# Keys and values computed once in pairs, and the gate's one-hot rows moved off VectorE

### What is the reference?

```python
xn = layernorm(x)
q, k, v = xn @ Wq + bq, ctx @ Wk + bk, ctx @ Wv + bv          # 16 heads of 16
attn = sparsemax(q_h @ k_h.T / 4)                             # rows of 77, sum 1
x = x + concat_h(attn @ v_h) @ Wo + bo
xn = layernorm(x)
logits = xn @ gate_w.T                                        # 8 experts
idx = top_k(logits + lb_bias, 2)
w = sigmoid(logits[idx]); w = w / (sum(w) + 1e-6)
moe = sum_e w_e * (relu(xn @ w1_e.T)**2 @ w2_e.T)             # all experts, weight 0 if not chosen
x = x + moe + relu(xn @ cfc.T)**2 @ cproj.T
```

### What does the change do?

Context, keys and values no longer belong to each batch's turn. The context of all 16 batches is loaded at the start (two batches first, fourteen after the attention weights) into the room of `sw_all`. In turns 0 and 1, behind the scores, TensorE works through eight pairs of batches: two batches' contexts transposed into `h_ps`, keys of both with 154 columns at a time, values of both into `y_ps`. `kT` and `v_pad` hold all batches. ScalarE and VectorE take these results at places given in their turns, with the waits shown.

GpSimd makes the one-hot rows (`late_pick`, five instructions) between its two subtractions of round 1, then after the second the verdict on the attention (`mid_verdict`, two) and the normalised weights (one) ahead of the square roots. VectorE's late_gate ends with the two places; `late_weights` has a sum and a reciprocal, behind a wait for late_pick. ScalarE's positive part of the attention gives its sum as the accumulator output; the tolerance is summed over the heads too, and the comparison is of one number for a token and tile instead of sixteen. The tolerance's factor is 1.25e-7 instead of 5e-7. TensorE's count is of two columns. `attnT` holds one tile instead of two, the buffers `x1n` and `y` share room with `wv_sb` and `wk_sb`. The unused halves of `v_pad` shared by two heads are laid out in 48 columns for two heads instead of 64; its zeroing covers 6144 columns instead of 1024.

```diff
@@ sync
-            def load_context(b):
-                sp.wait_ge(ctxT_done.sem, ctxT_done.at(b - 1))
-                sp.dma_start(ctx_sb[:], ctx_in[b]).then_inc(ctx_loaded.sem, 16)
+            sp.dma_start(ctx_sb[:, 0:2], ctx_in[0:2].rearrange("b k d -> k b d")).then_inc(ctx_loaded, 16)
...
             for dst, src in ((wk_sb, wk), (wv_sb, wv), (wq_sb, wq), (wo_sb, wo)):
                 sp.dma_start(dst[:], chunked(src)).then_inc(w_att, 16)
+            sp.dma_start(ctx_sb[:, 2:], ctx_in[2:].rearrange("b k d -> k b d")).then_inc(more_loaded, 16)
@@ gpsimd
+            def mid_verdict(m):
+                pool.wait_ge(attn_ready.sem, attn_ready.at(m))
+                pool.wait_ge(check_chain.sem, check_chain.at(m, 4))
+                pool.wait_ge(count_done.sem, count_done.at(m - 1))
+                pool.tensor_tensor(unsettled[:], asum[:], tol_sum[:], ALU.subtract).then_inc(check_chain.sem, 1)
+                pool.wait_ge(check_chain.sem, check_chain.at(m, 5))
+                pool.tensor_scalar(unsettled[:], unsettled[:], -float(NH), 0.0, ALU.add, ALU.is_gt
+                                   ).then_inc(unsettled_known.sem, 1)
+            def late_pick(m):
+                pool.wait_ge(gate_chain.sem, gate_chain.at(m))
+                pool.tensor_copy(best_f[:], best_at[:, :, 0:2]).then_inc(pick_chain.sem, 1)
...
+                pool.tensor_tensor(apart[:],
+                                   iota[:].rearrange("p (a b e) -> p a b e", a=1, b=1).broadcast_to([P, T, 2, E]),
+                                   best_f[:].rearrange("p t (j o) -> p t j o", o=1).broadcast_to([P, T, 2, E]),
+                                   ALU.subtract).then_inc(pick_chain.sem, 1)
...
+                pool.tensor_scalar(apart_all, apart_all, 0.0, None, ALU.is_equal).then_inc(pick_chain.sem, 1)
...
+                pool.tensor_tensor(chosen[:], apart[:, :, 0], apart[:, :, 1], ALU.add).then_inc(pick_chain.sem, 1)
...
+                pool.tensor_tensor(wsel[:, :, 0:E], sigm[:], chosen[:], ALU.mult).then_inc(pick_chain.sem, 1)
             def late_weight_roots(m):
+                pool.wait_ge(w_chain.sem, w_chain.at(m))
+                pool.tensor_tensor(wnorm[:], wsel[:, :, 0:E], wrec..., ALU.mult).then_inc(w_ready.sem, 1)
@@ gpsimd, turn
-                    for t in range(T):
-                        subtract(b, p, 1, t)
+                    subtract(b, p, 1, 0)
+                if late:
+                    late_pick(b - 2)
+                if new:
+                    subtract(b, p, 1, 1)
+                if mid:
+                    mid_verdict(b - 1)
                 if late:
                     late_weight_roots(b - 2)
@@ scalar
+            def pair_context(i):
+                act.wait_ge(ctxT_done.sem, ctxT_done.at(i))
+                act.wait_ge(v_done.sem, v_done.at(i - 1))
+                act.activation(ctxT, h_ps[:, 0]..., ACT.Copy).then_inc(ctxT_taken.sem, 1)
+            def pair_keys(i):
+                act.wait_ge(k_done.sem, k_done.at(i))
+                for c in range(KC):
+                    last = act.activation(kT[:, c, 2 * i:2 * i + 2, :], h_ps[:, 1, c, 0:2 * NK]..., ...)
-                act.activation(attn[:, t], attn[:, t], ACT.Relu).then_inc(attn_ready.sem, 1)
+                act.activation(attn[:, t], attn[:, t], ACT.Relu, accum_out=asum[:, t:t + 1]
+                               ).then_inc(attn_ready.sem, 1)
@@ scalar, turn
+                def keys_on(i):
+                    if b < 2:
+                        i += PAIRS // 2 * b
+                        pair_keys(i)
+                        if i < PAIRS - 1:
+                            pair_context(i + 1)
...
+                if b == 0:
+                    pair_context(1)
+                if b == 1:
+                    keys_on(0)
...
                     sign_relu(b, p, 0, 0)
+                    keys_on(1)
                     sign_relu(b, p, 0, 1)
+                    keys_on(2)
...
                     new_norm(b + 1, q)
+                keys_on(3)
                 if new:
                     sign_relu(b, p, 1, 0)
@@ tensor
+            def pair_values(i):
+                pe.wait_ge(v_taken.sem, v_taken.at(i - 1))
+                for j in range(2):
+                    for k in range(KC):
+                        last = pe.matmul(y_ps[0:NK, j, :], ctxT[:, k, j * NK:(j + 1) * NK], wv_sb[:, k, :], ...)
@@ tensor, turn
-                if new:
-                    new_context(b)
+                if b == 0:
+                    pair_context(0)
+                    pair_keys(0)
                 l1(0)
                 if late:
                     late_unsettled(b - 2)
                 if new:
-                    new_keys(b)
                     new_turned(b, 0)
...
                     new_scores(b, 1)
+                if b < 2:
+                    for i in range(PAIRS // 2 * b, PAIRS // 2 * (b + 1)):
+                        if i:
+                            pair_keys(i)
+                        pair_values(i)
+                        if i < PAIRS - 1:
+                            pair_context(i + 1)
...
-                if new:
-                    new_values(b, late)
@@ vector, turn
+                values(0)
                 newton_and_gates(mid, b - 1, q, 3, 4)
...
-                newton_and_gates(new, b, p, 0, 6)
+                newton_and_gates(new, b, p, 0, 6, lambda: values(1))
+                values(2)
                 gates(7)
+                if mid:
+                    mid_tolerance_sum(b - 1)
                 if late:
                     late_gate(b - 2)
-                if new:
-                    new_values(b, p)
+                values(3)
+                if late:
+                    late_weights(b - 2)
                 gates(8)
-                if mid:
-                    mid_check(b - 1)
```

More of the change, by code:

```diff
@@ L207, in xattn_moe_kernel @@
         block = stack.enter_context(nc.Block())
+        PAIRS = NB // 2
         N_ATT_LOADS = 4 + 8
@@ L247, in store, with turn @@
                 sp.dma_start(out[f].rearrange("(t p) d -> p t d", p=P), y[:]).then_inc(out_stored.sem, 16)
-            def turn(b, p, q, ctx=False, new=False, late=False, old=False):
-                if ctx:
-                    load_context(b + 1)
+            def turn(b, p, q, new=False, late=False, old=False):
                 if new:
@@ L654, in late_unsettled, with late_product @@
                 pe.wait_ge(unsettled_known.sem, unsettled_known.at(m))
+                pe.wait_ge(v_taken.sem, v_taken.at(PAIRS - 1))
                 pe.wait_ge(y_ready.sem, y_ready.at(m - 2))
-                pe.matmul(y_ps[0:1, 0, 0:1], unsettled_any[:], ones[:], start=True, stop=True
-                          ).then_inc(count_done.sem, 1)
-            def late_product(m, p, t, new):
+                for t in range(T):
+                    last = pe.matmul(y_ps[0:1, 0, 0:1], unsettled[:, t:t + 1], ones[:], start=(t == 0),
+                                     stop=(t == T - 1))
+                last.then_inc(count_done.sem, 1)
+            def late_product(m, t, new):
+                pe.wait_ge(v_taken.sem, v_taken.at(m // 2))
                 pe.wait_ge(attn_checked.sem, attn_checked.at(m))
@@ L676, in late_product @@
                         c, quad = h // 8, h % 8 // 2
-                        last = pe.matmul(m_ps[32 * quad:32 * quad + 32, t, c * P:(c + 1) * P], v_pad[:, p, h, :],
-                                         attnT[:, t, place, :], start=(h % 2 == 0), stop=(h % 2 == 1))
+                        last = pe.matmul(m_ps[32 * quad:32 * quad + 32, t, c * P:(c + 1) * P], v_pad[:, m, h // 2, (h % 2) * DH:(h % 2 + 2) * DH],
+                                         attnT[:, place, :], start=(h % 2 == 0), stop=(h % 2 == 1))
                 last.then_inc(o_done.sem, 1)
@@ L766, in turn @@
                 if late:
-                    late_product(b - 2, p, 1, new)
+                    late_product(b - 2, 1, new)
                 if late:
@@ L784, in turn @@
                 if late:
-                    late_roots(b - 2, new)
+                    late_roots(b - 2)
             turns(pe, turn)
@@ L791, in _ @@
         def _(dve):
-            for t, v in ((v_pad, 0.0), (signs[:, :, :, :, NK:SW - 1], 26.0), (signs[:, :, :, :, SW - 1:], 25.0),
-                         (zeros, 0.0)):
+            for t, v in ((v_pad, 0.0), (signs[:, :, :, :, NK:SW - 1], 26.0), (signs[:, :, :, :, SW - 1:], 25.0)):
                 dve.memset(t[:], v).then_inc(consts, 1)
@@ L829, in new_tau, with newton @@
                 dve.tensor_reduce(top_sum[:, t], top8[:, t], AX.X, ALU.add).then_inc(top_chain.sem, 1)
-            def newton(b, p, r, between):
+            def newton(b, p, r, between, gap=None):
                 n0 = 4 * r
@@ L853, in newton @@
                                       ).then_inc(f_summed.sem, 1)
+                    if gap is not None and t == 0:
+                        gap()
                 dve.wait_ge(signs_folded.sem, signs_folded.at(b, rt(r, 1)))
```

(7 more changed lines are left out.)

191 lines of the change are left out of this document (88 added, 103 removed).

### What does the profiler show before the change?

How to read it: one execution, slowest core, us unless ns; L and a number is a source line. 1 busy time by engine, 2 the same in 40 slices (tenths; PEclk the granted TensorE clock), 3 DMA queues, 4 the chain that set the end, 5 groups by cost and what they waited for, 6 DMA issues and landing times.

```text
span 973.8 us, 14666 instructions
## 1 busy us (share of the span) xinstructions
PE 824.5 (85%) x4960; PEld 687.1 (71%) x4960; DVE 732.9 (75%) x1892; ACT 592.3 (61%) x882; POOL 528.8 (54%) x476
## 2 busy tenths in 40 slices
PE   2250749999998989999999989898999999889998
PEld 1130527877787878878787878787787878668887
DVE  1478686888979888888888898888888878944222
ACT  1366574767677686767666766767676767553321
POOL 3447572757465665747575646657474757433010
PEclk9765667999999999999999999999999999989999
DMA  7100001010201001010102020010101010101010
GB/s 239 53 1 14 0 11 48 12 58 1 69 2 44 26 12 59 12 58 13 58 2 69 1 66 5 12 59 11 59 12 58 1 55 2 55 1 46 10 56 11
DMA packets 16182, 33.59 MB, mean 34 GB/s; under 512 B 1979, under 2 KB 12904, under 8 KB 14056
## 3 DMA queue, kind: packets, MB, share of 16 engines
q1 hardware_dynamic: 13760, 27.61, 9.0%
q0 software_dynamic: 1248, 4.73, 1.5%
q10 hardware_dynamic: 1096, 0.29, 0.2%
HBM read 28.30 MB, written 4.33 MB: 33 GB/s over the span
## 4 chain that ended last, share of the span: by engine, by line
PE 38%; DVE 32%; issue 11%; ACT 8%; POOL 8%; DMA 2%; ACTq 0%; DVEq 0%; POOLq 0%
PE y_ps L725 12%; PE h_ps L712 9%; PE s_ps L669 6%; DVE fsum L852 6%; PE m_ps L677 4%; DVE g L995 4%; POOL over L309 4%; ACT signs L462 4%; DVE asum L883 4%; DVE first L966 3%; DVE fold_a L849 3%; PE m_ps L685 3%; PE m_ps L628 3%; DVE fold_b L856 2%; ACT hid L508 2%
## 5 line engine op out<-in xcount | busy, mean ns | idle before, releaser
L309 POOL TENSOR_TENSOR over<-S,tau 128x1232 f32<-128x1232 f32 x128 | 286.1, 2251 | 209.9 <-DVE tau L868 207.4
L725 PE MATMUL y_ps<-w_sb,hid 128*128 128x256 f32 x1152 | 280.6, 387 | 50.6 <-ACT hid L508 46.2
L725 PEld LDWEIGHTS y_ps<-w_sb,hid 128*128 128x128 f32 x1152 | 213.7, 191 | 98.2 <-ACT hid L508 67.3
L712 PE MATMUL h_ps<-x1nT,w_sb 128*128 128x256 f32 x1152 | 277.6, 384 | 0.0
L712 PEld LDWEIGHTS h_ps<-x1nT,w_sb 128*128 128x128 f32 x1152 | 216.2, 192 | 30.5 <-issue 3.0
L464 ACT ACTIVATE over<-over 128x1232 f32<-128x1232 f32 x128 | 155.7, 1228 | 4.5 <-POOL over L309 1.5
L852 DVE TENSOR_REDUCE fsum<-over 128x16 f32<-128x1232 f32 x96 | 137.3, 1430 | 23.5 <-ACT over L464 23.5
L508 ACT ACTIVATE hid<-g 128x512 f32<-128x512 f32 x144 | 89.9, 625 | 92.6 <-DVE g L995 92.1
L995 DVE SCALAR_TENSOR_TENSOR g<-h_ps,sw_all 128x512 f32<-128x512 f32 x128 | 87.3, 683 | 55.3 <-PE h_ps L712 40.6
L462 ACT ACTIVATE signs<-over 128x1232 bf16<-128x1232 f32 x96 | 117.1, 1220 | 18.9 <-POOL over L309 18.9
L476 ACT ACTIVATE attnT<-s_ps 77x512 f32<-77x512 f32 x128 | 65.9, 591 | 71.8 <-PE s_ps L669 71.8
(11 more groups left out here) (100 smaller groups left out, 1037.3 us busy)
## 6 DMA issues: line engine op xcount, KB each, us to landing
sw_all<-sw_scratch SPq DMA_DIRECT2D x16, 1024.0 KB, 5.2
x_sb<-in_x SPq DMA_DIRECT2D x16, 256.0 KB, 2.7
w_sb<-in_w POOLq DMA_DIRECT2D x2, 2048.0 KB, 12.0
out_y<-y SPq DMA_DIRECT2D x16, 256.0 KB, 5.5
ctx_sb<-in_ctx SPq DMA_DIRECT2D x16, 77.0 KB
wk_sb<-in_wk SPq DMA_DIRECT2D x1, 256.0 KB
wv_sb<-in_wv SPq DMA_DIRECT2D x1, 256.0 KB
wq_sb<-in_wq SPq DMA_DIRECT2D x1, 256.0 KB
```

What stands on the lines that cost most here:

```text
L309: return pool.tensor_tensor(dst, S[:, p, t], tau[:, p, t].rearrange("p (h o) -> p h o", o=1).broadcast_to([P, NH, NK]), ALU.subtract)
L712: last = pe.matmul(h_ps[:, i % 2, c, :], w1_sb[:, e, k, c * P:(c + 1) * P], x1nT[:, p, k, :], start=(k == 0), stop=(k == KC - 1))
L725: last = pe.matmul(y_ps[:, t, :], hid[:, i % 2, c, t * P:(t + 1) * P], w2_sb[:, e, c, :], start=(i == 0 and t == 0 and c == 0), stop=(i == ...
```

### How fast was the old version?

| | us |
|---|---|
| median of 3 runs | 976.02 (974.1 to 976.25) |
| the profiled execution's own time | 975.64 |
| its span | 973.8 |
| PE busy | 824.5 (85%) |
| PEld busy | 687.1 (71%) |
| DVE busy | 732.9 (75%) |
| ACT busy | 592.3 (61%) |
| POOL busy | 528.8 (54%) |

### What happened to the run time?

The kernel now needs 1.2% less time.

| | us |
|---|---|
| predicted | 963.3 (953 to 974) |
| the changed kernel, median of 4 runs | 962.67 (959.08 to 965.24) |
| the kernel before, beside it | 975.56 (974.1 to 976.25) |
| ratio | 0.9878, 95% interval 0.9854 to 0.9901 |
| the profiled execution's own time, and its span | 965.24, 963.4 |

The time came out as forecast, but as the sum of terms that were off in both directions. (The profiled execution is the longest of the four.) First the page's busy times and its chain (compare: PE 38%, DVE 32%, POOL 8%).

A forecast was written before the change was run, and what follows sets the result against it. No single engine was taken to bound the kernel, but what ends last at the turn's border, next GpSimd's path. 975.64 - 9.8 (full turns, less l1(0) of turn 16) - 2.5 (turns 0 to 3) = 963.3 us, range 953 to 974.

The forecast's parts named there:

- Which part is the gain: Turn border: neither TensorE's nor VectorE's savings are the gain; what ends last there when both are shorter decides.
- GpSimd's path: From tau to the square roots: eight moved operations cost 2.5 us, roots ready at 364.37 instead of 363.44, TensorE waits two microseconds.
- The turn: Full turns 4 to 15: about 52.4 us, l2(0) 0.84 earlier in each, 10.1 us in twelve.
- l1(0) at 364.6, later than before: Turn border: TensorE's first l1 starts at 364.6 instead of 364.35, after waiting for the square roots and transposing `sw`.
- The port's hold: Round 1 on VectorE: GpSimd's square roots hold up the first fold, which would otherwise run 1.3 us earlier.
- VectorE's copy: Copy of the count ahead of l2(0): done at 368.7, in time by 0.3 us.
- ScalarE's sum: Attention's positive part with accumulator output: 0.1 us more, between 0 and 0.3, with over two microseconds of room.
- Turns 0 to 3: First turns together: 2.5 us saved, between -6 and +8.
- Some 0.5: Start: the larger first context load and the first pair's wider keys cost some 0.5 us.
- some 1.6 us late: Turn 0: ScalarE waits for the last transposes ahead of the signs, some 1.6 us late; turn 1 catches most up.
- The pair work holds ScalarE: Rival, turns 0 and 1: pairs cost 8 us, ScalarE's waits delay signs 5 and 6 us; about 973, chance 0.13.
- the drain: End of the kernel, from turn 16's l1(0): nothing in its chain changes, 0.

The follow-up runs named there:

- the gate alone: Kernel before plus one-hot rows, verdict and weights' product on GpSimd and ScalarE's attention sums; context, keys, values as before: 993.2 us, ratio 1.0212.
- the pairs alone: Changed kernel with context, keys and values in pairs, but gate, attention sums and comparison on VectorE as before: 974.0 us, ratio 0.9995.
- the verdict's 0.60: Changed kernel with GpSimd's two verdict operations behind the square roots instead of ahead of them: 950.3 us, ratio 0.9744.
- also filled: The gate alone, plus seven transposes nobody reads in TensorE's wait for the square roots: 973.9 us, ratio 0.9992.
- the order's edit: Changed kernel, verdict behind the square roots, and ScalarE's copies of contexts 3 and 4 in turns 0 and 1 moved later: 946.0 us, ratio 0.9692.
- all three: Changed kernel with verdict behind the square roots, large context load behind the weights, and ScalarE's later copies of contexts 3 and 4: 943.97 us, ratio 0.9689.
- context and verdict: Changed kernel with the verdict behind the square roots and the large context load behind the attention weights: 948.4 us, ratio 0.9701.
- roots first: All three, with GpSimd's product, square roots and verdict ahead of its second subtraction, and VectorE's count copy behind tile 0's sum: 988.4 us, ratio 1.0138.

### Why was the prediction right, and where it was not?

**Which part is the gain.** The prediction said that neither TensorE's nor VectorE's saved work is the gain, as the border waits for what ends last. Shown: at full rate a turn is 53.34 before, 53.17 with the gate alone, 53.07 with the pairs alone, and 51.96 with both: 0.17 and 0.27 alone, 1.38 together.

**GpSimd's path.** Right, and 0.1 too dear: eight operations took 1.47 + 0.60 + 0.29 = 2.36 us instead of 2.5. The estimate made from the Trainium skill ("GPSIMD Engine Reference", section "Engine selection") was 3.5; the rows of small operations were the better guide, and the eight took 0.19 to 0.31 each. That GpSimd is the limit is shown by the verdict's 0.60, which gave 0.62 a turn.

**The turn.** 52.4 was forecast; at full rate it was 51.96. l1(0) to l2(0) took 4.22 instead of 4.42, and the way from tau to the end of the square roots 9.97 (350.09 to 360.06) instead of 10.23 (354.14 to 364.37).

**The step that failed: TensorE's clock.** "l1(0) at 364.6, later than before" counted the new wait of 2 us as two microseconds and nothing more. It also lengthened four of the twelve turns of the profiled run by 1.1 to 1.7 us, 5.9 in all. The Trainium skill ("TensorE: Matmul & The Clock Gate", section "HAM oscillation — how this bites in real kernels") says that waits in a loop put the engine back to its slow clock, so that what follows begins cold; its example is a wait for DMA of 3 to 5 us. The trace agrees, and already for shorter ones: border waits of 2.0 us were at times followed by half rate, and those of 1.25 to 1.64 never in these kernels. The prediction had no rival for it. The 12 turns saved 11.0 where 12 x 0.84 = 10.1 was forecast: the shorter turn paid for the clock, and that the two nearly cancel is luck.

**The port's hold.** The prediction let the square roots hold the first fold of round 1. They don't: that fold ran at 359.20 for 0.48 us in the middle of the 2.93. In all twelve turns the first fold took 0.48 or 0.49 beside the power. The second fold, beside GpSimd's spread of the keys (L295), took 0.66 to 1.07. So what the prediction took from the Trainium skill ("SBUF — State Buffer", section "Who interferes with whom") is seen beside subtractions (1.79, 0.87) and beside that spread, and not beside this power; why not, stays open. VectorE's copy was 1.1 us early instead of the 0.3 forecast.

**ScalarE's sum.** 0.1 was taken; it shows as an instruction of its own, 0.2 us, off the path. By form, after the change:

```profile
L506 ACT ACTIVATE attn<-attn 128x1232 f32<-128x1232 f32 x32 | 39.2, 1227 | 0.0
L506 ACT ACTIVATION_READ_ACCUMULATOR attn<-attn 128x1 f32 x32 | 6.3, 195 | 0.0
```

**Turns 0 to 3.** The worst terms. "Some 0.5" for the start was 3.1 (12.94 against 9.87). Most of it goes when the large load is issued behind the weights: kernels with the load ahead start at 12.2 to 13.4, those with it behind at 10.3 to 11.1, and those without it (the kernel before, the gate alone, also filled) at 9.9 to 10.3. `v_pad` was right (5.18 us, done at 7.3). Turn 0 "some 1.6 us late" was 6.3 (signs at 54.77 against 48.48): 3.1 is the start, 0.8 lies between it and GpSimd's subtraction (50.07 - 12.94 = 37.1 against 46.20 - 9.87 = 36.3), and 2.4 is ScalarE's, whose signs began 4.7 behind the start of that subtraction instead of 2.3. Turn 1 caught up little: turn 2's signs, by the forecast's terms 0.5 + 0.4 - 2.5 = 1.6 early, were 5.1 late (110.11 against 105.04). The rival *The pair work holds ScalarE* is in part what happened in these turns: half rate at the last values and ScalarE's in-order wait of 5.07 for transposes, though a pair took 3.9 to 6.4 us from values to values and not 8. ScalarE's share is shown by the order's edit: turn 0's signs began 2.3 behind the subtraction again (46.45 to 48.73), and of the 4.7 us by which the border into turn 3 came nearer to the start some 3.2 are left when the queries' clock is taken off (3.0 in all three against context and verdict, the same way). At that border the changed kernel was 4.5 us late (151.14 against 146.60), where these terms gave 0.7 early. Turn 3 then gained 3.1 (1.8 - 0.3 = 1.5 forecast), and the last two turns and the drain 0.8 (0 forecast).

**Sum.** In spans: 4.5 - 3.1 - 11.0 - 0.8 = -10.4, against a forecast of -0.7 - 1.5 - 10.1 = -12.3. Held ScalarE, which the prediction named, and a border that costs more than its wait, which it did not, were both there, and a faster turn paid for most of it. The mechanism of the full turn was right; that the median came out within 1 us of the forecast was partly luck.

### What carries over to other kernels?

Price a new wait of the matmul engine twice: once for its length, and once for the half-rate work that may follow it, which falls on the path when nothing there has slack. Order the short operations on the engine that ends last before looking for work to remove: two operations behind the square roots instead of ahead gave 12.3 us, nearly as much as the whole change. And before moving a two-input operation to an idle engine, look at what runs beside it: a product of 0.17 us became 1.79.

### What was not expected of the hardware?

- A wait of 2.0 us on TensorE was followed by half rate (2.8 to 3.4 us for 1.89) in four of eight such borders of the changed kernel, and work without a reader in it took that away. A wait of 2.33 at the next border (833.69) was not followed by it, nor were those of 1.82 to 1.84 ahead of l2(8) in the kernel before, while one of 1.77 ahead of the scores in roots first was: these runs give no length at which it begins. Runs of the gate alone spread over 16 us (9.7 without the slowest), those with the pause filled over 3 (972.6 to 975.4).
- The issue of a 256 KB load right behind one of 1078 KB took SyncE 3.54 us instead of 0.47 (2.8 to 3.6 in all seven kernels with that order).
- VectorE's update of tau in round 3 (128x32) took 0.19 us in four of the twelve turns and 2.27 to 2.29 in eight. GpSimd's subtraction begins with it: 7 to 20 ns before it in the eight, 1 to 4 ns before it in the four, and in these the subtraction itself took 2.31 instead of 2.25. Those four are the three turns of 51.6 and the shortest of the half-rate ones.

```profile
387.96 2.28 DVE L909 SCALAR_TENSOR_TENSOR tau<-step,tau 128x32 f32<-128x32 f32 x1
```
